# A two-layer graph network on one core: where TensorE waits for partial sums, four byte buffers, and a new seam between two attentions

## The chip, the cores and the metric

One core of a Trainium2 chip runs the whole program. The metric is the device time of one execution in microseconds, the median of several. The kernel before took 1000.22 us (three runs, 1000.07 to 1002.25).

## What is computed

N = 4096 nodes with 128 features each, and a matrix `adj` of 4096 x 4096 float32 (64 MB) that holds zeros and ones. Shortened:

```python
def _gat_layer(h, adj, W, b):
    att = h @ h.T / sqrt(128)
    A = softmax(where(adj > 0, att, -9e15), axis=1)
    A = A * 0.5;  A[d, d] += 0.5
    # the first nf1 rows, nf1 = number of entries in column 0 of adj, become rows of the identity
    return relu(A @ (h @ W.T + b))

h = relu(layernorm(x))
x = x + _gat_layer(_gat_layer(h, adj, W0, b0), adj, W1, b1)
h = relu(layernorm(x))
a_hat = adj + eye;  s = a_hat.sum(1) ** -0.5
x = x + ((a_hat * s[:, None] * s[None, :]) @ h) @ W.T + b
```

So there are two attentions over the same `adj` and then one plain aggregation with it.

## The kernel before, in words

**Units.** The score matrix is symmetric, so only its upper part is computed. It is cut in 8 strips of 512 rows (`b`, 0 to 7) and, within a strip, in units of 256 columns (`u`); strip `b` begins at u = 2b, and v = u - 2b counts its units. The list `SEQ` (L244) has 72 units, g = 0 to 71, and each attention walks it. The first two units of a strip lie on the diagonal. Each later one is in `PAIR` (56 units) and is used twice: for its own strip, and turned for the strip of its columns.

**One unit on the engines** (`first`, L1331 for TensorE, L1061 for VectorE, L668 for ScalarE). TensorE computes the scores of the next unit (`scores`), then the second half of the turned part of the unit before (`mix_turned(g - 1, 1)`), then turns half of this unit's exponentials (`turn_exp`, 4 transposes), then `mix` (L1287: 8 products into `pAcc`), turns the other half, and begins the turned part (`mix_turned(g, 0)`). ScalarE takes the exponential of the scores (L666). VectorE multiplies it by adj (`mask`, L1050), adds the finished turned part of the unit before from the bank `pMisc` to a sum in memory (`keep_first_part`, L1006 to L1022), and masks the two turned halves (`mask_turned`, L1058). Every engine works in the order written here. In the first attention TensorE waits for `part_kept`, the count of `keep_first_part`, right after `turn_exp(g, 0)` and so ahead of `mix` (L1346). In strip 0 it prepares the projected features (`make_feat`) and turns rows of x (`turn_h`) between these two, into `pMisc`; in the unit v = 3 of strips 1 to 6 it turns the new rows of the strip before (`turn_h1`), also into `pMisc`. ScalarE then keeps the high part of such rows (`high_of_x`, L642; `high_of_h1`, L655), VectorE the low part (`low_of_x`, `low_of_h1`), since the scores are made from split rows, three products for one.

**Loading adj.** It is loaded during the first attention only, as 140 loads (`LOADS`, L253): four row loads for every four units (1024 columns each; 512 at the beginning and where a strip begins in the middle), and one column load for each unit in `PAIR`. Load k goes from DRAM into one of 3 float32 chunks; ScalarE casts it to bytes (`cast_adj`, L625) into one of 2 byte buffers `nat`; a DMA transpose on SP (`turn_adj`, L449) puts it into `adjT`, where it stays for the rest of the program. A cast waits for its chunk and for the landing of the transpose that used its byte buffer before. SP issues strictly in order: transpose k, after cast k and after whatever still needs the place in `adjT` (`place_free`, L429), and behind it load k + 3 (L470 to L474). A planner (L280 to L289) gives each unit its casts ahead of time (`casts_at`), after an assumed pace of the units. In a unit ScalarE does the exponential, then a preparation if there is one, then the casts (L669 to L677).

**Epilogue and seam.** After a strip, VectorE adds `pAcc` to the sum of turned parts (`make_rest` has added a tiny term to it), divides, adds, and takes the norms of the new rows (`first_post`, letters A, B, C, M, N, spread over the units of the next strip by `first_post_at`). Between the attentions (L1113 to L1136 on VectorE, L1464 to L1479 on TensorE) lie the epilogue of the last strip, the test of the largest norm (`largest`, `top`, `all_safe`), which decides between two forms of the second attention, the first scores of the second attention (`first_scores`, L1275) and four groups of its features (`make_feat(1, 0)` to `make_feat(1, 3)`).

Of the kernel before, what the change touches and what calls it, by code (L numbers as in the profile page):

```python
# [5 lines left out]
ALU = mybir.AluOpType  # L6
# [17 lines left out]
def build(nc, x, adj, W0, b0, W1, b1, Wg, bg, out):  # L24
# [8 lines left out]
    CHUNKS, NATS = 3, 2  # L33
# [13 lines left out]
    with ExitStack() as ctx:  # L47
# [47 lines left out]
        square, square_at, o = place("square", [P, RT, P], F32, offset=o)  # L95
        feat_total, _, _ = place("feat_total", [P, RT, P], F32, offset=square_at)
# [124 lines left out]
        def feat_bank(L, grp):  # L221
            if L == 0:
                return pMisc[:, :]
            return (pMisc[:, :], pAcc[:, 0, :], pAcc[:, 1, :], pMisc[:, :])[grp] if grp < 4 else (pMisc, pTurn)[grp % 2][:, :]
# [29 lines left out]
        for b, u in SEQ:  # L254
            if u % 4 == 0 or u == 2 * b or (b, u) == (0, 2):
                wide = 2 if u % 4 == 0 and (b, u) != (0, 0) else 1
                LOADS += [("rows", b, tt, u // 2, wide) for tt in range(RT)]
            NEEDS.append(len(LOADS))
            if u >= 2 * b + 2:
                LOADS.append(("cols", b, u, b, 2))  # L260
# [15 lines left out]
        def may_cast(k, g):  # L276

            return all(kk + NATS > k or at + 2 <= g for kk, at in HELD)

        PACE, LEAD = 2.95, 10.0  # L280
        casts_at, spent, k = [], 0.0, 0
        for g, (b, u) in enumerate(SEQ):
            while k < len(LOADS) and may_cast(k, g) and (k < NEEDS[g] + (g in PAIR) or PACE * sum(load[4] / 2 for load in LOADS[:k + 1]) <= spent + LEAD):
                k += 1
# [46 lines left out]

        def rest_of(r):
# [13 lines left out]
        def first_post_at(b, v):  # L346
# [4 lines left out]
            return {4: ("A", "B", "C", "HMN"), 2: ("A", "BCM")}[n][v]  # L351
# [269 lines left out]
        def _(act):  # L621
# [46 lines left out]
            def first():  # L668
                for g, (b, u) in enumerate(SEQ):  # L669
                    act.wait_ge(scores_ready[0], g + 1)  # L670
                    exp_of(0, g)
                    if b == 0 and u % 2 == 0 and u // 2 + 1 < GROUPS:
                        high_of_x(u // 2 + 1)
                    if 0 < b < NB - 1 and u - 2 * b == 3:
                        high_of_h1(b - 1)
                    for k in range(casts_at[g], casts_at[g + 1]):
# [63 lines left out]
        def _(dve):  # L740
# [87 lines left out]
            def epilogue(L, b, step, alone=False):  # L828
# [5 lines left out]
                if step == 0:  # L834
                    if L == 0:
                        wait(dve, h1_turned, b)
                    else:
# [34 lines left out]
            def norms(b, step):  # L872
                if step == 0:
                    dve.wait_ge(epi_step[0], b * EPI[0] + 4)
                    nc.vector.tensor_tensor(square[:, :, :], mixed[:, :, 0:E], mixed[:, :, 0:E], ALU.mult)\
                        .then_inc(epi_step[0], 1)
                else:
                    dve.wait_ge(epi_step[0], b * EPI[0] + 5)
                    nc.vector.tensor_reduce(norm[:, RT * b:RT * (b + 1)], square[:, :, :], AX_X, ALU.add)\
# [181 lines left out]
            def first():  # L1061
                for g, (b, u) in enumerate(SEQ):
# [7 lines left out]
                    if g - 1 in PAIR:  # L1070
                        keep_first_part(g - 1)
                    if g in PAIR:
# [42 lines left out]
            make_rest(last)  # L1115
            norms(last - 1, 1)
            dve.wait_ge(prob_used[0], len(SEQ))
            for letter in "ABC":
                first_post(last, letter)
            norms(last, 0)  # L1120
            keep_feat(1, 0)
            norms(last, 1)
            dve.wait_ge(epi_step[0], NB * EPI[0])
            nc.vector.tensor_reduce(largest[:, :], norm[:, :], AX_X, ALU.max).then_inc(norm_top, 1)
            low_of_h1(last - 1)
            low_of_h1(last)
# [3 lines left out]
            nc.vector.tensor_scalar(all_safe[:, :], top[:, :], SAFE_SCORE / SCALE, None, ALU.is_le).then_inc(range_known, 1)  # L1130
            for grp in range(1, AHEAD):
# [83 lines left out]
        def _(pe):  # L1215
# [16 lines left out]
            def make_feat(L, grp):  # L1232
# [3 lines left out]
                else:  # L1236
                    pe.wait_ge(h1_low, grp + 1)
                    if grp in (1, 2):
                        pe.wait_ge(acc_kept[0], NB)
                    if grp == 3:  # L1240
# [90 lines left out]
            def first():  # L1331
# [4 lines left out]
                for g, (b, u) in enumerate(SEQ):  # L1336
# [7 lines left out]
                    if g in PAIR:  # L1344
                        turn_exp(0, g, 0)
                        wait(pe, part_kept[0], PAIR[g])  # L1346
                    if b == 0:
                        prepare_at(u)
                    if 0 < b < NB - 1 and v == 3:
                        turn_h1(b - 1)  # L1350
                    mix(0, b, u, 1, g, 2 * b)
# [114 lines left out]
            first_scores(0)  # L1466
            turn_h1(NB - 2)
# [3 lines left out]
            make_feat(1, 2)  # L1471
# [3 lines left out]
            pe.wait_ge(feat_ready[1], 1)  # L1475
            nc.tensor.transpose(pMisc[0:1, P:2 * P], largest[:, :], ident[:, :]).then_inc(norm_turned, 1)
            make_feat(1, 3)
# [27 lines left out]
```

## Time and profile before

| | us |
|---|---|
| median of three runs | 1000.22 |
| profiled execution | 1001.33 |
| its span, first to last instruction | 999.2 |
| first attention, strip 0, from its first mix | 123.8 |
| first attention, strips 1 to 6 | 311.7 |
| from mix 70 to the first mix of the second attention | 23.8 |

The profile shows one execution. Its page gives the busy share of each engine and the chain of work that ended last; the views used below are the busy times of stretches, the timeline, which names behind an instruction how long its engine sat idle before it and what ended that, and the waits of single lines. PE is TensorE, PEld its weight loads, DVE VectorE, ACT ScalarE, SPq the queue of SP.

The columns of a row of stretches are: from and to, their length, then the busy time of PE, PEld, DVE, ACT and POOL with the number of instructions in brackets, the share of full clock granted to TensorE, the mean busy share of the 16 DMA engines, and the GB/s that they moved. A row of the timeline gives start, duration, engine, line, operation, what it writes and reads, and in square brackets the idle time of the engine before it with what ended it.

### The profile page before, as it was taken

What the parts mean: (1) busy time and instruction counts of PE and PEld (TensorE: products, weight loads), DVE (VectorE), ACT (ScalarE), POOL (GpSimd) and SP (SyncE); (2) the same over time, 40 slices, a digit from 0 to 9 for tenths busy, and PEclk for the clock granted to TensorE, in tenths of its full rate; (3) what the DMA queues carried; (4) which work ended last, traced back from release to release, by engine and by line L of the source; (5) the groups of instructions that cost most, each with busy time, mean ns of one, the idle gap of its engine ahead of it and who ended that gap; (6) DMA issues with size and microseconds to landing.
All of it is one profiled execution on the core that took longest, in us unless ns stands there. A gap on an engine that the chain in (4) does not pass through costs nothing.

```text
span 999.2 us, 16938 instructions
## 1 busy us (share of the span) xinstructions
PE 952.4 (95%) x6710; PEld 866.8 (87%) x6710; DVE 578.2 (58%) x1153; ACT 403.3 (40%) x713; POOL 62.9 (6%) x65
## 2 busy tenths in 40 slices
PE   6898899999999999988999999999999999999998
PEld 4798799888888888877999999999999999788886
DVE  5455446446546555657455575576666677855453
ACT  3445465555565655531121212121222122486664
POOL 2242200000000000000600000000000000000000
PEclk9999999999999999999899999999999999999999
DMA  7967798986898969820000000000000000310000
GB/s 168 247 177 204 169 231 194 228 213 168 195 236 182 239 157 227 188 54 1 2 1 4 11 12 1 12 12 1 11 12 12 11 22 12 95 43 32 11 22 23
DMA packets 110291, 95.94 MB, mean 96 GB/s; under 512 B 73088, under 2 KB 84096, under 8 KB 110208
## 3 DMA queue, kind: packets, MB, share of 16 engines
q1 hardware_dynamic: 109696, 94.60, 39.0%
q8 instruction: 55, 0.90, 0.4%
q14 instruction: 28, 0.23, 0.1%
q10 hardware_dynamic: 432, 0.20, 0.1%
q0 software_dynamic: 80, 0.02, 0.1%
HBM read 73.81 MB, written 4.19 MB: 78 GB/s over the span
## 4 chain that ended last, share of the span: by engine, by line
PE 74%; DMA 9%; DVE 6%; ACT 5%; issue 4%; SPq 2%; DVEq 0%; POOL 0%; ACTq 0%
PE pAcc L1296 22%; PE pMisc L1380 15%; DMA adjT<-nat 8%; PE pTurn L1367 7%; PE pS L1404 6%; PE pS L1405 6%; PE pS L1219 5%; PE pS L1217 5%; PE pS L1218 5%; ACT nat L637 1%; ACT prob L666 1%; ACT nat L632 1%; DVE prob L1050 1%; DVE spare L1020 1%; SPq L458 1%
## 5 line engine op out<-in xcount | busy, mean ns | idle before, releaser
L1296 PE MATMUL pAcc<-feat,prob 128*128 128x129 f32 x2304 | 292.5, 281 | 13.8 <-DVE part_sums L1021 4.4
L1296 PEld LDWEIGHTS pAcc<-feat,prob 128*128 128x128 f32 x2304 | 273.6, 195 | 30.4 <-DVE part_sums L1021 14.7
L666 ACT ACTIVATE prob<-pS 128x1024 f32<-128x1024 f32 x144 | 146.9, 1020 | 377.7 <-PE pTurn L1367 320.8
L1050 DVE TENSOR_TENSOR prob<-prob,adjT 128x1024 f32<-128x1024 f32 x144 | 177.4, 1232 | 112.9 <-ACT prob L666 74.6
L1367 PE MATMUL pTurn<-ident,prob 128*128 128x128 f32 x896 | 135.2, 274 | 5.2 <-ACT prob L666 5.2
L1217 PE MATMUL pS<-high 128*128 128x512 f32 x288 | 126.4, 439 | 1.5 <-DVE low L765 1.5
L1380 PE MATMUL pMisc<-feat,turned_prob 128*128 128x129 f32 x896 | 118.4, 275 | 0.0
L1380 PEld LDWEIGHTS pMisc<-feat,turned_prob 128*128 128x128 f32 x896 | 113.1, 191 | 4.7 <-DVE tiny_row L826 0.2
L1219 PE MATMUL pS<-high,low 128*128 128x512 f32 x288 | 114.3, 397 | 0.0
L1218 PE MATMUL pS<-low,high 128*128 128x512 f32 x288 | 113.5, 394 | 0.0
L1367 PEld LDWEIGHTS pTurn<-ident,prob 128*128 128x128 f32 x896 | 106.0, 142 | 8.5 <-ACT prob L666 5.5
L1058 DVE TENSOR_TENSOR turned_prob<-pTurn,adjT 128x512 f32<-128x512 f32 x112 | 77.4, 691 | 56.1 <-PE pTurn L1367 54.7
L1404 PE MATMUL pS<-adj_wide,z_high 128*128 128x512 f32 x256 | 102.9, 402 | 2.0 <-DVE adj_wide L1185 2.0
L1058 DVE TENSOR_TENSOR spare<-pTurn,adjT 128x512 f32<-128x512 f32 x88 | 60.7, 690 | 72.9 <-PE pTurn L1367 72.2
L1405 PE MATMUL pS<-adj_wide,z_low 128*128 128x512 f32 x256 | 102.1, 399 | 0.0
L717 ACT ACTIVATE adj_wide<-adjT 128x512 fp32r<-128x512 uint8 x140 | 84.9, 628 | 40.0 <-PE pS L1405 39.9
L632 ACT ACTIVATE nat<-chunk 128x1024 uint8<-128x1024 f32 (+1 forms) x76 | 73.2, 964 | 64.3 <-DMA adjT<-nat 64.3
L1380 PE MATMUL pMisc<-feat,spare 128*128 128x129 f32 x704 | 92.9, 275 | 0.0
L1380 PEld LDWEIGHTS pMisc<-feat,spare 128*128 128x128 f32 x704 | 88.9, 191 | 3.6
L637 ACT ACTIVATE nat<-chunk 128x512 uint8<-128x512 f32 x112 | 69.4, 621 | 46.1 <-DMA adjT<-nat 41.2
L1185 DVE CAST adj_wide<-adjT 128x512 fp32r<-128x512 uint8 x116 | 48.9, 425 | 49.0 <-PE pS L1405 48.9
L1219 PEld LDWEIGHTS pS<-high,low 128*128 128x128 f32 x288 | 54.6, 190 | 12.7
(146 smaller groups left out, 765.8 us busy)
## 6 DMA issues: line engine op xcount, KB each, us to landing
chunk<-in_adj_dram SPq DMA_DIRECT2D x116, 512.0 KB, 4.9
chunk<-in_adj_dram SPq DMA_DIRECT2D x22, 256.0 KB, 3.1
adjT<-nat SPq DMA_TRANSPOSE x132, 3.9
x_in<-in_x_dram SPq DMA_DIRECT2D x8, 256.0 KB, 4.3
x_block<-in_x_dram SPq DMA_DIRECT2D x8, 256.0 KB, 2.7
x_scratch<-mixed SPq DMA_DIRECT2D x8, 256.0 KB, 2.2
x<-x_scratch SPq DMA_DIRECT2D x8, 256.0 KB, 6.3
out_dram<-res SPq DMA_DIRECT2D x7, 256.0 KB, 2.1
```

The lines of the kernel that those rows point to most:

```text
L666: nc.scalar.activation(expo, pS[:, g % 2, :, :], ACT.Exp, scale=SCALE).then_inc(exp_ready[L], 1)
L717: nc.scalar.activation(slot(k).rearrange("p (s i) -> p s i", s=2), adj_tile(b, t), ACT.Copy).then_inc(wide_by_act, 1)
L1050: nc.vector.tensor_tensor(halves(weights), halves(expo), adj_unit(b, u), ALU.mult).then_inc(prob_ready[L], 1)
L1058: nc.vector.tensor_tensor(turned(L, b, k), pTurn[:, :].rearrange("p (c j) -> p c j", c=2), adj_unit(u // 2, 2 * b + k)[:, :, u % 2, :], AL ...
L1217: nc.tensor.matmul(dst, a_high, b_high, start=True, stop=False)
L1218: nc.tensor.matmul(dst, a_high, b_low, start=False, stop=False)
L1219: return nc.tensor.matmul(dst, a_low, b_high, start=False, stop=True)
L1296: mm = nc.tensor.matmul(pAcc[:, t // 2, (t % 2) * W:(t % 2 + 1) * W], prob[:, buf, h, t * P:(t + 1) * P], feat[:, 2 * u + h, :], start=(fi ...
L1367: mm = nc.tensor.transpose(pTurn[:, (2 * c + h) * P:(2 * c + h + 1) * P], prob[:, 0, h, (2 * k + c) * P:(2 * k + c + 1) * P], ident[:, :])
L1380: mm = nc.tensor.matmul(pMisc[:, t * W:(t + 1) * W], turned(L, b, k)[:, c, t * P:(t + 1) * P], feat[:, RT * b + 2 * k + c, :], start=(k == ...
L1404: nc.tensor.matmul(agg_bank(b), z_high[:, t, :], slot(k), start=(t == 0), stop=False)
L1405: nc.tensor.matmul(agg_bank(b), z_low[:, t, :], slot(k), start=False, stop=(t == NJ - 1)).then_inc(adj_used, 1)
```

## The change

- `NATS`: four byte buffers `nat` for two. Their space comes from `square`: the norms now square into `mixed` itself (blocks 0 to 5) or into the block's features (6, 7), and `feat_total` lies in `mixed`. The epilogue's add waits for the norms of the block before.
- TensorE waits for `part_kept` ahead of `mix` only in strip 0 and at v = 3; the wait in `mix_turned(g, 0)` remains.
- The row loads for units 4 to 7 come as two sets of halves (units 4 and 5, then 6 and 7): 144 loads.
- The planner gives a unit at most three casts ahead of need; the first two of a unit come before `high_of_x` and `high_of_h1`.
- The seam: `first_scores(0)` and `turn_h1(6)` stand ahead of the last mix; `make_rest(7)` and B, C of block 6 ahead of the last mask; M, N ahead of the last epilogue; `low_of_h1(6)` first and `low_of_h1(7)` after the range test; `make_feat(1, 2)` behind the transpose of the largest norms; other banks for groups 0 and 2.

```diff
-    CHUNKS, NATS = 3, 2
+    CHUNKS, NATS = 3, 4
...
-            return (pMisc[:, :], pAcc[:, 0, :], pAcc[:, 1, :], pMisc[:, :])[grp] if grp < 4 else (pMisc, pTurn)[grp % 2][:, :]
+            return (pAcc[:, 0, :], pAcc[:, 1, :], pAcc[:, 0, :], pMisc[:, :])[grp] if grp < 4 else (pMisc, pTurn)[grp % 2][:, :]
...
-            if u % 4 == 0 or u == 2 * b or (b, u) == (0, 2):
-                wide = 2 if u % 4 == 0 and (b, u) != (0, 0) else 1
+            if u % 4 == 0 or u == 2 * b or (b == 0 and u in (2, 6)):
+                wide = 2 if u % 4 == 0 and (b > 0 or u >= 8) else 1
...
-            return all(kk + NATS > k or at + 2 <= g for kk, at in HELD)
+            return all(kk + min(CHUNKS, NATS) > k or at + 2 <= g for kk, at in HELD)
...
-            while k < len(LOADS) and may_cast(k, g) and (k < NEEDS[g] + (g in PAIR) or PACE * ...
+            begin = k
+            while k < len(LOADS) and may_cast(k, g) and (k < NEEDS[g] + (g in PAIR) or k < begin + MOST and PACE * ...
...
+        def square_of(b):
+            return mixed[:, :, 0:E] if b < NB - 2 else feat_block(b)[:, :, 0:E]
...
-            return {4: ("A", "B", "C", "HMN"), 2: ("A", "BCM")}[n][v]
+            return {4: ("A", "B", "C", "HMN"), 2: ("ABC", "MN")}[n][v]
...
                     exp_of(0, g)
+                    first_casts = range(casts_at[g], min(casts_at[g + 1], casts_at[g] + FIRST_CASTS))
+                    for k in first_casts:
+                        cast_adj(k)
                     if b == 0 and u % 2 == 0 and u // 2 + 1 < GROUPS:
                         high_of_x(u // 2 + 1)
                     if 0 < b < NB - 1 and u - 2 * b == 3:
                         high_of_h1(b - 1)
-                    for k in range(casts_at[g], casts_at[g + 1]):
+                    for k in range(first_casts.stop, casts_at[g + 1]):
                         cast_adj(k)
...
                         wait(dve, h1_turned, b)
+                        wait(dve, epi_step[0], b * EPI[0])
...
                         keep_first_part(g - 1)
+                    if g == len(SEQ) - 2:
+                        make_rest(NB - 1)
...
-            make_rest(last)
-            norms(last - 1, 1)
+            low_of_h1(last - 1)
             dve.wait_ge(prob_used[0], len(SEQ))
-            for letter in "ABC":
+            for letter in "ABCMN":
                 first_post(last, letter)
-            norms(last, 0)
-            keep_feat(1, 0)
-            norms(last, 1)
             dve.wait_ge(epi_step[0], NB * EPI[0])
             nc.vector.tensor_reduce(largest[:, :], norm[:, :], AX_X, ALU.max).then_inc(norm_top, 1)
-            low_of_h1(last - 1)
-            low_of_h1(last)
+            keep_feat(1, 0)
...
             nc.vector.tensor_scalar(all_safe[:, :], top[:, :], SAFE_SCORE / SCALE, None, ALU.is_le).then_inc(range_known, 1)
+            low_of_h1(last)
...
-                    if grp in (1, 2):
+                    if grp == 0:
                         pe.wait_ge(acc_kept[0], NB)
+                    if grp == 2:
+                        pe.wait_ge(feat_ready[1], 1)
...
                         turn_exp(0, g, 0)
-                        wait(pe, part_kept[0], PAIR[g])
                     if b == 0:
+                        if g in PAIR:
+                            wait(pe, part_kept[0], PAIR[g])
                         prepare_at(u)
                     if 0 < b < NB - 1 and v == 3:
+                        pe.wait_ge(part_kept[0], PAIR[g])
                         turn_h1(b - 1)
+                    if g == len(SEQ) - 1:
+                        pe.wait_ge(exp_ready[0], g)
+                        first_scores(0)
+                        turn_h1(NB - 2)
                     mix(0, b, u, 1, g, 2 * b)
...
-            first_scores(0)
-            turn_h1(NB - 2)
             first_scores(1)
             make_feat(1, 0)
             make_feat(1, 1)
-            make_feat(1, 2)
             pe.wait_ge(h1_low, NB - 1)
             turn_h1(NB - 1)
             pe.wait_ge(norm_top, 1)
-            pe.wait_ge(feat_ready[1], 1)
             nc.tensor.transpose(pMisc[0:1, P:2 * P], largest[:, :], ident[:, :]).then_inc(norm_turned, 1)
+            make_feat(1, 2)
             make_feat(1, 3)
```

## Rows read from the trace of the kernel before

**Rows 1.** The page, part 1: busy us, share of the span, instructions.

```profile
PE 952.4 (95%) x6710; PEld 866.8 (87%) x6710; DVE 578.2 (58%) x1153; ACT 403.3 (40%) x713; POOL 62.9 (6%) x65
```

**Rows 2.** The page, part 4: the chain that ended last, by engine.

```profile
PE 74%; DMA 9%; DVE 6%; ACT 5%; issue 4%; SPq 2%; DVEq 0%; POOL 0%; ACTq 0%
```

**Rows 3.** Stretches: strip 0 from unit 2, strip 1, strips 1-6, seam (columns above).

```profile
32.44:144.74 112.30, 101.31 (x740) 94.01 (x741) 57.20 (x128) 56.67 (x120) 32.50 (x32) 0.95 0.83 198
...
144.74:226.69 81.95, 80.17 (x600) 73.38 (x601) 44.77 (x76) 45.29 (x90) 0.00 (x0) 1.00 0.91 215
144.74:456.43 311.69, 298.79 (x2220) 272.17 (x2221) 174.17 (x300) 164.22 (x329) 0.00 (x0) 1.00 0.80 187
456.43:480.26 23.83, 19.34 (x126) 18.02 (x126) 16.27 (x35) 3.61 (x5) 4.92 (x2) 0.84 0.01 2
```

**Rows 4.** The same view of the second attention's strips 1 to 6.

```profile
573.48:859.83 286.35, 286.15 (x2198) 268.92 (x2197) 191.98 (x365) 58.42 (x61) 6.05 (x6) 1.00 0.04 12
```

**Rows 5.** Timeline, one unit of strip 1: start, us, instruction, [idle before, what ended it].

```profile
164.65 2.05 PE L1296 MATMUL pAcc<-feat,prob 128*128 128x129 f32 x16
...
168.86 1.22 DVE L1050 TENSOR_TENSOR prob<-prob,adjT 128x1024 f32<-128x1024 f32 x1 [0.31 <-ACT prob L666]
...
170.70 0.15 DVE L1021 TENSOR_TENSOR part_sums<-pMisc,part_sums 128x2 f32<-128x2 f32 x1
...
170.90 1.86 PEld L1296 LDWEIGHTS pAcc<-feat,prob 128*128 128x128 f32 x16 [0.38 <-DVE part_sums L1021]
```

**Rows 6.** Timeline, two mixes in a row of the second attention's strip 1.

```profile
603.91 1.95 PE L1296 MATMUL pAcc<-feat,prob 128*128 128x129 f32 x16
...
609.75 1.50 PE L1296 MATMUL pAcc<-feat,prob 128*128 128x129 f32 x12
```

**Rows 7.** The mix's line, strips 1 to 6: what ended its idle time, us, times.

```profile
  DVE part_sums L1021: 19.1, 35
```

**Rows 8.** Timeline, weight loads of `turn_h1` in strip 1.

```profile
158.01 0.42 PEld L1305 LDWEIGHTS pMisc<-ident,mixed 128*128 128x128 f32 x4 [0.39 <-DVE part_sums L1021]
```

**Rows 9.** Timeline of strip 2: a cast, the exponential behind it, a transpose on SP.

```profile
249.47 1.06 ACT L632 ACTIVATE nat<-chunk 128x1024 uint8<-128x1024 f32 x1 [2.49 <-DMA adjT<-nat]
...
250.53 1.00 ACT L666 ACTIVATE prob<-pS 128x1024 f32<-128x1024 f32 x1
250.58 1.19 SPq L458 DMA_TRANSPOSE adjT<-nat  x1
```

**Rows 10.** Column loads of adj, 144 to 230 us, to landing; the fastest 20 us.

```profile
DMA to landing us min/median/max: 3.7/5.0/5.5
...
28.00:48.00 20.00, 16.29 (x121) 14.48 (x119) 8.76 (x20) 10.55 (x20) 6.31 (x6) 1.00 1.03 252
```

**Rows 11.** Strip 0: two units without a stall; three waits in the timeline.

```profile
65.35:79.55 14.20, 13.91 (x111) 12.95 (x110) 8.77 (x22) 6.99 (x13) 6.21 (x6) 1.00 0.70 178
...
47.33 1.23 DVE L1050 TENSOR_TENSOR prob<-prob,adjT 128x1024 f32<-128x1024 f32 x1 [4.09 <-DMA adjT<-nat]
...
96.68 0.60 ACT L642 ACTIVATE high<-pMisc 128x512 fp32r<-128x512 f32 x1 [2.41 <-PE pMisc L1229]
...
106.49 0.63 ACT L637 ACTIVATE nat<-chunk 128x512 uint8<-128x512 f32 x1 [4.30 <-DMA adjT<-nat]
```

**Rows 12.** Timeline, ScalarE ahead of the first casts of unit 0.

```profile
18.30 0.60 ACT L642 ACTIVATE high<-pTurn 128x512 fp32r<-128x512 f32 x1 [3.76 <-PE pTurn L1229]
```

**Rows 13.** The seam: timeline of VectorE and TensorE, and the half-clock stretch.

```profile
463.82 0.69 DVE L848 TENSOR_TENSOR mixed<-pAcc,feat 128x516 f32<-128x516 f32 x1
...
466.86 0.69 DVE L875 TENSOR_TENSOR square<-mixed 128x512 f32<-128x512 f32 x1
...
471.96 0.30 PE L1217 MATMUL pMisc<-W1T_high,high 128*128 128x128 f32 x1 [1.58 <-DVE top L1128]
...
475.11 0.45 PE L1217 MATMUL pMisc<-W1T_high,high 128*128 128x128 f32 x1 [0.98 <-DVE feat L772]
...
472.70:482.90 10.20, 9.22 (x44) 9.06 (x43) 4.29 (x7) 2.05 (x2) 7.28 (x3) 0.50 0.01 2
```

More of the change, by code:

```diff
@@ L94, in build @@
         nat, _, o = place("nat", [P, NATS, CC], U8, offset=o)
-        square, square_at, o = place("square", [P, RT, P], F32, offset=o)
-        feat_total, _, _ = place("feat_total", [P, RT, P], F32, offset=square_at)
+        feat_total, _, _ = place("feat_total", [P, RT, P], F32, offset=mixed_at)
         W1T_high, _, o = place("W1T_high", [P, P], F32R, offset=o)
@@ L276, in may_cast @@
         def may_cast(k, g):
-            return all(kk + NATS > k or at + 2 <= g for kk, at in HELD)
-        PACE, LEAD = 2.95, 10.0
+            return all(kk + min(CHUNKS, NATS) > k or at + 2 <= g for kk, at in HELD)
+        PACE, LEAD, MOST, FIRST_CASTS = 2.95, 10.0, 3, 2
         casts_at, spent, k = [], 0.0, 0
         for g, (b, u) in enumerate(SEQ):
-            while k < len(LOADS) and may_cast(k, g) and (k < NEEDS[g] + (g in PAIR) or PACE * sum(load[4] / 2 for load in LOADS[:k + 1]) <= spent + LEAD):
+            begin = k
+            while k < len(LOADS) and may_cast(k, g) and (k < NEEDS[g] + (g in PAIR) or k < begin + MOST and PACE * sum(load[4] / 2 for load in LOADS[:k + 1]) <= spent + LEAD):
                 k += 1
@@ L874, in norms @@
                     dve.wait_ge(epi_step[0], b * EPI[0] + 4)
-                    nc.vector.tensor_tensor(square[:, :, :], mixed[:, :, 0:E], mixed[:, :, 0:E], ALU.mult)\
+                    nc.vector.tensor_tensor(square_of(b), mixed[:, :, 0:E], mixed[:, :, 0:E], ALU.mult)\
                         .then_inc(epi_step[0], 1)
@@ L878, in norms @@
                     dve.wait_ge(epi_step[0], b * EPI[0] + 5)
-                    nc.vector.tensor_reduce(norm[:, RT * b:RT * (b + 1)], square[:, :, :], AX_X, ALU.add)\
+                    nc.vector.tensor_reduce(norm[:, RT * b:RT * (b + 1)], square_of(b), AX_X, ALU.add)\
                         .then_inc(epi_step[0], 1)
```

## The prediction

> **What bounds the kernel now.** I read the page first: TensorE is busy for 95% of the span [rows 1], so time can be won only where TensorE waits or runs slowly. The chain of waits says how much that is: 74% of it is TensorE itself, and 9%, some 90 us, is DMA of adj [rows 2]. adj is loaded in the first attention alone, so all of that lies before 456 us. Third, the two attentions against each other: they walk the same 72 units in the same order, and the second loads nothing. Strips 1 to 6 take 311.69 us in the first [rows 3] and 286.35 us in the second, where TensorE never stops [rows 4]: 25.3 us too many. Fourth, one unit in the timeline. A unit with a turned part runs for 6.25 us from mix to mix in the first attention [rows 5] and 5.84 us in the second [rows 6]. The difference stands in the row: the mix's weight load waited 0.38 us for `part_sums`, although the mask that the mix reads had been ready earlier. On VectorE `keep_first_part` is queued behind the mask (168.86 + 1.22 = 170.08), so it ends at 170.85. That wait ended the idle time of the mix 35 times, 19.1 us by TensorE and its weight loads together [rows 7].
>
> **Part 1: the wait for partial sums.** It leaves the mix and stays where `pMisc` is written ahead of the mix: all of strip 0, and the unit with v = 3 of each strip (`turn_h1`). The units that lose it are those from v = 4 on: 10, 8, 6, 4 and 2 in strips 1 to 5, none in strip 6: 30. Each gains 6.25 - 5.84 = 0.41 us: **12.3 us**. The wait does not come back later in the unit, since `mix_turned` still has it, but there the second attention has it too and runs at 5.84 [rows 6]. What stays of the 25.3: six `turn_h1`, each 0.42 us of weight loads behind its 0.39 us wait [rows 8], near 5 us, and some 1.7 us at the ends of strips, by the same comparison. So about 6.3 us are left for stalls by loads.
>
> **Part 2: four byte buffers, and casts ahead of split rows.** The rows of strip 2 show such a stall. A cast waited 2.49 us for a transpose to land, because its byte buffer was that of two loads before; the exponential stood behind it on ScalarE and began at 250.53 [rows 9], and TensorE had to wait for that unit's mask. Four buffers remove this wait, not the one for the chunk: three chunks remain, and on SP load k + 3 stands behind transpose k. With two casts ahead of `high_of_h1` ScalarE works while it used to wait for `turn_h1`, so loads start sooner too. Two stalls must stay. In strip 2 SP itself held a transpose until `rest_ready` (issued at 250.58 [rows 9]), with every later load behind it: about 1 us. At the start of strip 7 it is the same with `part_kept`: about 1.7 us. Of 6.3 us I take **3.0 us**; bounds -4 (the faster units run into the loads) and 6.3.
>
> Can the loads follow? Strip 1 moves 215 GB/s over 81.95 us at a DMA share of 0.91 [rows 3]. At 0.41 us less in ten units it needs 215 x 81.95 / 77.9 = 226 GB/s. The best 20 us of the trace moved 252 [rows 10]. The loop of one chunk is cast 1.06, transpose issue 1.19 [rows 9] and load to landing 5.0 (3.7 to 5.5) [rows 10], with 0.3 between them: 7.6 us for three loads, at worst 8.1. The new pace, two loads a unit, allows 3 x 5.84 / 2 = 8.76. The loads can follow, with little to spare.
>
> The Trainium skill speaks against the buffers here: "DMA: Bandwidth & Descriptors", section "Issuing engines are not separate DMA queues", says that all DMAs of a core run on the same 16 engines and interleave. By that rule more transposes in flight only lengthen the loads beside them, and part 2 is worth nothing; the share of 0.91 leans that way, the 252 GB/s against it. No run here shows which holds.
>
> **Part 3: strip 0.** From unit 2's mix on it takes 112.3 us [rows 3]. A pair of units without a stall takes 14.20 us, all preparations and the kept wait included [rows 11]. Its fourteen units are seven pairs, 99.4: 12.9 us of stalls. Three kinds: the mask of unit 4 waited 4.09 us for the wide transposes of rows 4 to 7; a cast waited 4.30 us with the exponential behind it; and ScalarE sat idle 2.41 us for `high_of_x` while a loaded chunk lay ready [all rows 11]. The halves for units 4 to 7 take 4 x 320 KB, five microseconds at 252 GB/s, out of the way of unit 4; the buffers and the cast order act on the others. At the very start ScalarE idles 3.76 us ahead of `high_of_x(1)` [rows 12], and two of the casts behind it now come first, so the first loads into the ring start about 4 us sooner; TensorE gets some 2 us of that. Of 14.9 I take two thirds, **10 us**, as unit 4 and unit 8 still get their last rows only just in time; bounds 4 (halves and start alone) and 15. What it costs: four more transposes on SP, 4 x 1.19 us [rows 9], and four more loads, bounded by as much again: 5 to 10 us of its time; covered as long as casts, not SP, set the pace.
>
> **Part 4: the seam.** From mix 70 to the first mix of the second attention 23.83 us pass [rows 3]. Before: the epilogue's add at 463.82, square at 466.86 [rows 13], then on VectorE `keep_feat`, the norm's sum, `low_of_h1(6)`, with `turn_h1(7)` and the range test behind them, so that `make_feat(1, 4)` began at 475.11, that is 11.29 us after the add [rows 13]. After, from the same add: 3.04 to the square, then VectorE's operations at the square's 0.69 each: square, sum, `keep_feat(1, 0)`, with 0.3 for the largest between (5.5); `make_feat` 2 and 3, which now fill the wait for the range, at 1.3 each (8.1; two took 5.15 us at half clock, 475.11 to 480.26); `keep_feat(1, 3)` and its wait 0.9: 9.0 us, 2.3 less. The add itself: B and C of block 6 move ahead of the last mask, which delays mix 71 by 1.3 us (`first_scores(0)`, moved there, covers 1.4 us of it), but MN alone stands between mask and add, not five operations: 0.4 us less. Together **2.7 us**. Then the clock: TensorE ran at a granted 0.50 (1.2 GHz) for 10.2 us, soon after a gap of 1.58 us ahead of 471.96 [rows 13]. In the new order I work out gaps of 0.7, 0.4 and 1.0 us, apart from each other, and take it that the clock holds; then the 5.15 us are 2.6: **2.5 us**. Bounds of part 4: 0 and 6. The added wait of the epilogue for the norms is VectorE waiting for itself: at most one shortest operation, 0.15 us [rows 5], in each of seven strips; behind it is queued the add that frees `pAcc`. I take nothing for it.
>
> The Trainium skill, "TensorE: Matmul & The Clock Gate", section "What's actually happening", says that the array's default is the throttled clock and that activity releases it. The trace agrees: half clock behind the seam's gaps. Were the new gaps enough for it as well, part 4 would be worth 2.7 us.
>
> **Sum.** 12.3 + 3.0 + 10 + 5.2 = 30.5 us. The profiled execution took 1001.33 us (span 999.2), so 970.8 for such a one; the median of the three runs, 1000.22, becomes **970 us**.
>
> **Rivals.** (A) *The loads take the wait over.* If a chunk's loop grows from 7.6 to 9.4 us, that is to today's three loads in 1.5 units of 6.25 us, then strips 1 to 5 keep their pace and part 1 gives nothing: 3 + 10 + 5.2 = 18, **982 us**. For: the share of 0.91 [rows 3]. Against: 252 GB/s, and 5.0 us for a load [rows 10]. (B) *The clock falls in the seam again*: 2.5 less, **972 us**; for: three gaps remain there; against: none is as long as the 1.58 us [rows 13]. (C) *It doesn't do what it says:* three chunks limit the casts anyhow, so the fourth buffer stays empty and the order is worth nothing; only halves, start, part 1 and the seam's order act: 12.3 + 4 + 2.7 = 19, **981 us**. For: every cast in strip 1 has its own chunk to wait for; against: the byte buffer, not the chunk, held the casts of [rows 9]. (D) *Slower.* Casts now stand ahead of `high_of_x` and `high_of_h1`. A cast that waits for its chunk delays the split rows, then `low`, and TensorE waits for `low` ahead of `mix_turned`. There are 7 + 6 such places; the gain is used up from 30.5 / 13 = 2.3 us a place. If in each a cast waited for a whole load, 5.0 us [rows 10], less the 2.41 us that ScalarE idles there anyhow [rows 11], it is 2.6 x 13 = 34 us: **1004 us**. Against: the planner has these loads begun a unit ahead, and two casts of 1.06 us fit into the idle time.
>
> **How the numbers follow.** The forecast has 0.62, A 0.14, B 0.10, C 0.08, D 0.04, and 0.02 are left for A with C and losses in strip 0, about no change. Range: downward all upper bounds, 12.3 + 6.3 + 15 + 6 = 39.6, so 960; upward 12.3 - 4 + 4 + 0 = 12.3, so 988, which holds A, B and C. About 0.2% is what a measurement of this kernel tells from no change: faster 0.94, same 0.02, slower 0.04.
>
> **What would show it.** Right: mixes of strips 1 to 5 start 5.84 us apart from v = 4 on, with no `part_sums` ahead of them; `high_of_x` and `high_of_h1` begin without idle time; strip 0 takes near 104 us from its unit 2 on; no half clock between mix 70 and the second attention; 18 to 19 us from the one to the other. Wrong: exponentials that begin late behind casts (A), casts that still begin in pairs at landings (C), `low` as what TensorE waits for (D).

## The result and the profile after

The changed kernel took 969.64 us (median of four executions, 969.28 to 970.39), the kernel before 1001.06 beside it: a ratio of 0.9687, 95% interval 0.967 to 0.9703. The forecast was 970. So the total was right; the terms under it were not all right, and the experiments are about them. The profiled execution of after has a span of 968.5 us.

First the page of after: engines (busy us, share of the span, instructions), and the first line of the chain that ended last.

```profile
PE 940.7 (97%) x6710; PEld 863.0 (89%) x6710; DVE 579.8 (60%) x1153; ACT 401.4 (41%) x721; POOL 62.9 (6%) x65
...
PE 78%; DMA 9%; DVE 4%; issue 3%; ACT 3%; SPq 2%; DVEq 0%; ACTq 0%
PE pAcc L1303 24%; PE pMisc L1393 16%; PE pTurn L1380 8%; DMA chunk<-in_adj_dram 7%; PE pS L1417 6%; PE pS L1418 6%; PE pS L1222 5%; PE pS L1224 5%; PE pS L1223 5%; SPq L461 2%; DMA adjT<-nat 1%; ACT nat L640 1%; ACT nat L635 1%; DVE prob L
```

TensorE went from 95% [rows 1] to 97%. The DMA in the chain is still 9% [rows 2], but it is now loads of a chunk (7%), hardly transposes (1%); before, the page put it down to transposes (8%).

Then the stretches of after, the answer to [rows 3]: strip 0 from unit 2, strip 1, strips 1 to 6, the seam, and the first unit of the second attention (columns as there).

```profile
31.96:131.24 99.28, 95.90 (x743) 88.92 (x741) 58.43 (x128) 57.14 (x125) 33.51 (x32) 1.00 0.92 222
131.24:209.04 77.80, 77.47 (x601) 73.11 (x601) 44.72 (x76) 44.38 (x90) 0.00 (x0) 1.00 0.95 227
131.24:429.13 297.89, 292.21 (x2221) 272.96 (x2221) 174.54 (x300) 161.90 (x329) 0.00 (x0) 0.99 0.82 196
429.13:450.00 20.87, 18.70 (x125) 17.17 (x126) 16.45 (x35) 3.60 (x5) 4.81 (x2) 0.88 0.01 2
450.00:458.38 8.38, 8.38 (x47) 7.91 (x48) 3.26 (x3) 1.02 (x1) 7.66 (x7) 0.68 0.01 2
```

Strip 0 from unit 2 went from 112.30 to 99.28. Of these 13.0 us, 7.6 are idle time of TensorE (11.0 before, 3.4 after: length less PE busy), and 5.4 go with its clock: it was granted 0.95 there before and 1.00 after, and the same work takes 95.90 us instead of 101.31. Strip 1 went from 81.95 to 77.80, strips 1 to 6 from 311.69 to 297.89, the seam from 23.83 to 20.87. The granted clock of 0.88 and 0.68 in the last two rows says that TensorE fell to 1.2 GHz in the seam again.

What ended the idle time ahead of the mix in the whole of after (us, times), where [rows 7] has strips 1 to 6 of before:

```profile
  DVE prob L1057: 15.3, 25
  DVE mixed L855: 4.0, 7
  issue: 2.3, 6
  DVE part_sums L1022: 0.4, 1
```

The wait for `part_sums` is gone but for one place in strip 0, and the mixes in strip 1 follow each other at the pace of the second attention [rows 6]. Their weight loads begin at

```profile
144.88 1.86 PEld L1303 LDWEIGHTS pAcc<-feat,prob 128*128 128x128 f32 x16
150.71 1.86 PEld L1303 LDWEIGHTS pAcc<-feat,prob 128*128 128x128 f32 x16
156.54 1.86 PEld L1303 LDWEIGHTS pAcc<-feat,prob 128*128 128x128 f32 x16
162.37 1.86 PEld L1303 LDWEIGHTS pAcc<-feat,prob 128*128 128x128 f32 x16
```

5.83 us apart, with no idle time ahead of them, where [rows 5] has 6.25 and 0.38.

The times of all kernels by stretch, from their profiled executions (us; "tail" is from the last mix to the end of the span):

| kernel | strip 0 from unit 2 | strips 1 to 6 | seam | next unit | tail |
|---|---|---|---|---|---|
| before | 112.3 | 311.7 | 23.8 | 7.1 | 136.0 |
| changed | 99.3 | 297.9 | 20.9 | 8.4 | 134.2 |
| wait put back | 99.5 | 309.0 | 19.7 | 7.9 | 134.7 |
| two buffers | 105.0 | 298.0 | 19.9 | 7.8 | 135.9 |
| three buffers | 99.3 | 298.0 | 19.6 | 8.1 | 134.2 |
| casts behind | 108.9 | 299.1 | 20.4 | 7.3 | 136.0 |
| two buffers, casts behind | 123.1 | 309.2 | 18.9 | 7.1 | 135.7 |
| wide loads | 99.7 | 296.7 | 20.7 | 6.9 | 135.9 |
| old seam | 100.5 | 296.9 | 24.7 | 8.1 | 134.2 |
| before with part 1 | 112.1 | 302.4 | 24.4 | 8.2 | 134.5 |
| seam filled | 99.9 | 297.2 | 18.5 | 5.9 | 135.9 |
| casts later | 97.8 | 293.7 | 21.0 | 8.2 | 134.3 |
| both | 97.8 | 294.8 | 18.5 | 5.9 | 134.3 |
| both, tail filled | 98.5 | 294.3 | 18.5 | 5.8 | 134.2 |

Ratios below are to the kernel before on the same chip; a thousandth is 1 us. They carry some 0.002 of uncertainty each, so the stretches of the table say where, the ratios how much. A stretch is that of one execution, and the executions of a kernel differ: the profiled one of "two buffers, casts behind" was the slowest of ten, 5.4 us above their median.

### The profile page after: what moved, and what is told of

It is laid out like the page before. It is cut to its first block, busy times and chain, and to the rows that moved or that the text cites. A ratio compares the mean times of both kernels' runs of the same rounds, so it can differ in the third digit from the quotient of the medians.

```text
span 968.5 us, 16929 instructions
## 1 busy us (share of the span) xinstructions
PE 940.7 (97%) x6710; PEld 863.0 (89%) x6710; DVE 579.8 (60%) x1153; ACT 401.4 (41%) x721; POOL 62.9 (6%) x65
## 4 chain that ended last, share of the span: by engine, by line
PE 78%; DMA 9%; DVE 4%; issue 3%; ACT 3%; SPq 2%; DVEq 0%; ACTq 0%
PE pAcc L1303 24%; PE pMisc L1393 16%; PE pTurn L1380 8%; DMA chunk<-in_adj_dram 7%; PE pS L1417 6%; PE pS L1418 6%; PE pS L1222 5%; PE pS L1224 5%; PE pS L1223 5%; SPq L461 2%; DMA adjT<-nat 1%; ACT nat L640 1%; ACT nat L635 1%; DVE prob L1057 1%; PE pMisc L1402 1%
## 5 line engine op out<-in xcount | busy, mean ns | idle before, releaser
L669 ACT ACTIVATE prob<-pS 128x1024 f32<-128x1024 f32 x144 | 147.2, 1022 | 426.5 <-PE pTurn L1380 365.1
L1303 PE MATMUL pAcc<-feat,prob 128*128 128x129 f32 x2304 | 289.4, 279 | 6.8 <-DVE mixed L855 4.0
L1303 PEld LDWEIGHTS pAcc<-feat,prob 128*128 128x128 f32 x2304 | 273.3, 194 | 16.6 <-DVE prob L1057 12.7
L723 ACT ACTIVATE adj_wide<-adjT 128x512 fp32r<-128x512 uint8 x140 | 84.2, 627 | 37.8 <-PE pS L1418 37.7
L1224 PEld LDWEIGHTS pS<-high,low 128*128 128x128 f32 x288 | 54.8, 190 | 12.9
```

Source lines behind the costliest of these rows:

```text
L669: nc.scalar.activation(expo, pS[:, g % 2, :, :], ACT.Exp, scale=SCALE).then_inc(exp_ready[L], 1)
L723: nc.scalar.activation(slot(k).rearrange("p (s i) -> p s i", s=2), adj_tile(b, t), ACT.Copy).then_inc(wide_by_act, 1)
L1224: return nc.tensor.matmul(dst, a_low, b_high, start=False, stop=True)
L1303: mm = nc.tensor.matmul(pAcc[:, t // 2, (t % 2) * W:(t % 2 + 1) * W], prob[:, buf, h, t * P:(t + 1) * P], feat[:, 2 * u + h, :], start=(fi ...
```

## The experiments

**The wait for partial sums, put back and alone.** The first kernel is the changed one with part 1 undone, the second the one before with part 1 alone:

```diff
                     if g in PAIR:
                         turn_exp(0, g, 0)
+                        wait(pe, part_kept[0], PAIR[g])
                     if b == 0:
-                        if g in PAIR:
-                            wait(pe, part_kept[0], PAIR[g])
                         prepare_at(u)
                     if 0 < b < NB - 1 and v == 3:
-                        pe.wait_ge(part_kept[0], PAIR[g])
                         turn_h1(b - 1)
```

> The changed kernel (969.6 us) with part 1 alone undone: every mix with a turned part waits for the partial sums again. My theory: the wait alone costs what it gained, 30 units x 0.41 = 12.3 us, so 982 us, units with v = 4 and later 6.25 us from mix to mix instead of 5.83. Rival: the buffers and the cast order have already taken the slack, so the loads set the pace of some of these units and the wait costs only part of it, under 9 us, below 979.

Measured: 0.9802 (0.978 to 0.9823), so 11.5 us more than as changed. The mix's idle time by cause there:

```profile
  DVE part_sums L1028: 12.7, 30
```

Thirty waits, 12.7 us: the count and the size of part 1. By the table strips 1 to 6 lose 11.1 us, all else stays. The theory stands.

> The kernel before with part 1 alone: the wait for partial sums leaves the mix, two byte buffers and the old order of casts stay. Theory: 12.3 us less, a ratio of 0.9877, since the loads can follow (7.6 us for the loop of a chunk, 8.76 allowed). Rival A: the loads set the pace of strips 1 to 5 without the buffers, and part 1 alone gives under 6 us: above 0.994.

Measured: 0.9947 (0.9926 to 0.9969), 5.3 us. Its profiled execution, whose other stretches differ little from before, shows 9.3 us in strips 1 to 6 (311.7 to 302.4); the rest of the difference is the spread of this kernel, whose executions lie between 990.6 and 998.1. By either number part 1 alone is worth less than the 11 to 12 us that its removal costs: without the buffers and the new order the faster units run into late loads now and then, and rival A has a part of the truth. Strip 1 still keeps the pace there (78.4 us, 77.8 as changed); strip 2 (69.9 against 67.6) and strip 4 (45.6 against 43.0) don't.

**Buffers and cast order, each undone, and both.** Two buffers used (the four stay allocated), or the casts behind the split rows:

```diff
-    CHUNKS, NATS = 3, 4
+    CHUNKS, NATS = 3, 2
...
-        PACE, LEAD, MOST, FIRST_CASTS = 2.95, 10.0, 3, 2
+        PACE, LEAD, MOST, FIRST_CASTS = 2.95, 10.0, 3, 0
```

> The changed kernel with two byte buffers used instead of four, the planner's hold following the smaller number. My theory: the cast waits again for the transpose of two loads before, which returns most of what strip 0 won beyond halves and start (6 us of my 10) and some of strips 1 to 6: 975 to 979. Rival C: in the trace of the changed kernel casts start 0.02 us after their chunk has landed, so three chunks limit them, and two buffers more are worth nothing: 969 to 970.5.

Measured: 0.9767 (0.9741 to 0.9793), 8.0 us. Strip 0 loses 5.7 us, strips 1 to 6 nothing; the rest is no more than the interval leaves open.

> The changed kernel with all casts behind the split rows, as before. My theory: ScalarE idles again ahead of high_of_x and high_of_h1 (2.41 us at unit 4 before), the loads start later, and strip 0 loses some 3 us, strips 1 to 6 some 1 us: 973 to 974. Rival C: the chunks limit, so the order is worth nothing: 969 to 970.5. Rival D, as far as it is left: the casts ahead delay the split rows, and the time falls below 969.

Measured: 0.9816 (0.9792 to 0.984), 12.9 us, three times what I expected. 9.6 us of it are in strip 0.

> The changed kernel with three byte buffers used instead of four; the planner's order of casts is the same. Rival C of the prediction: three chunks limit the casts, so the fourth buffer is worth nothing: a ratio of 0.9687, and strip 0 takes 99.3 us from unit 2. The other theory: the fourth matters as the third did; two buffers gave 0.9767, so three give some 0.972, and strip 0 some 102 us from unit 2.

Measured (`NATS = 3`): 0.9675 (0.9643 to 0.9707), no different from four, and strip 0 takes the same 99.3 us.

> The changed kernel with two byte buffers used and the casts behind the split rows; wait, halves and seam stay as changed. Alone, two buffers gave a ratio of 0.9767 (8.0 us more than 0.9687) and the order undone 0.9816 (12.9 us). If they act apart the sum is 20.9 us: 0.990. If either does part of the other's work: near what the parts were costed at, 13 to 17 us, 0.982 to 0.986. In strips 1 to 6 the traces give 298.0 us with two buffers, 299.1 with the old order, 297.9 as changed and 302.4 with part 1 alone; if one of the two suffices there, this kernel shows 302.

Measured: 0.9977 (0.9957 to 0.9996): 29 us lost, more than the sum of 20.9, and nearly all of the change's gain, with part 1, the halves and the new seam still in. Neither of my cases held: not "apart", and not "either does part of the other's work" in the sense of a smaller sum. With either one kept, most of the gain stays; without both it is gone, in strip 0 (123.1 us) and in strips 1 to 6 (309.2). Strip 0 from unit 2 with two buffers, with the casts behind, and with both undone:

```profile
29.47:134.43 104.96, 96.44 (x742) 88.96 (x741) 58.06 (x128) 58.33 (x129) 33.04 (x32) 1.00 0.92 216
```

```profile
31.70:140.60 108.90, 99.59 (x740) 92.25 (x741) 57.10 (x128) 56.26 (x126) 33.52 (x32) 0.97 0.85 206
```

```profile
31.59:154.66 123.07, 105.75 (x743) 97.67 (x741) 57.19 (x128) 57.52 (x129) 32.98 (x32) 0.92 0.76 182
```

Against as changed (3.4 us idle, 95.9 busy) TensorE idles 5.1, 5.9 and 13.9 us longer, and is busy 0.5, 3.7 and 9.9 us longer with the same work, at a granted clock of 1.00, 0.97 and 0.92. So of the 8.5 us by which the third loss exceeds the sum of the first two, 2.9 are waits and 5.6 longer work at the lower clock: in these executions most of the surplus is the half clock that comes with the stalls.

The mechanism can be read from ScalarE's groups in strip 0 from unit 2 on (busy us, mean ns, then idle time ahead and what ended it). As changed:

```profile
L635 ACT ACTIVATE nat<-chunk 128x1024 uint8<-128x1024 f32 (+1 forms) x22 | 18.9, 859 | 9.6 <-DMA chunk<-in_adj_dram 9.3
L640 ACT ACTIVATE nat<-chunk 128x512 uint8<-128x512 f32 x30 | 18.6, 621 | 12.2 <-DMA chunk<-in_adj_dram 12.1
L669 ACT ACTIVATE prob<-pS 128x1024 f32<-128x1024 f32 x15 | 15.3, 1018 | 16.9 <-PE pTurn L1380 16.6 <-DVE prob L1057 0.3
...
L645 ACT ACTIVATE high<-pMisc 128x512 fp32r<-128x512 f32 x6 | 3.5, 590 | 5.8 <-PE pMisc L1234 5.8
```

With the casts behind:

```profile
L635 ACT ACTIVATE nat<-chunk 128x512 uint8<-128x512 f32 (+1 forms) x24 | 20.1, 839 | 18.8 <-DMA chunk<-in_adj_dram 18.7
L640 ACT ACTIVATE nat<-chunk 128x512 uint8<-128x512 f32 x30 | 18.6, 621 | 19.1 <-DMA chunk<-in_adj_dram 19.1
L669 ACT ACTIVATE prob<-pS 128x1024 f32<-128x1024 f32 x14 | 14.1, 1008 | 0.1
...
L645 ACT ACTIVATE high<-pMisc 128x512 fp32r<-128x512 f32 x5 | 3.0, 597 | 14.7 <-PE pMisc L1234 14.7
```

With two buffers and the casts behind:

```profile
L635 ACT ACTIVATE nat<-chunk 128x512 uint8<-128x512 f32 (+1 forms) x24 | 20.1, 838 | 21.4 <-DMA adjT<-nat 21.4
L640 ACT ACTIVATE nat<-chunk 128x512 uint8<-128x512 f32 x30 | 18.6, 622 | 23.7 <-DMA adjT<-nat 23.7
L669 ACT ACTIVATE prob<-pS 128x1024 f32<-128x1024 f32 x15 | 15.1, 1008 | 5.4 <-PE pTurn L1380 5.4
...
L645 ACT ACTIVATE high<-pMisc 128x512 fp32r<-128x512 f32 x6 | 3.6, 597 | 18.6 <-PE pMisc L1234 18.6
```

The line to read is the exponential's, L669. As changed, ScalarE is ahead: it waits 16.6 us for TensorE to hand it work. With the casts behind it waits 0.1 us, so it is late in every unit, and TensorE waits, mostly not for it directly: 5.6 of its 9.3 us of idle time lie ahead of `turn_h`, for the partial sums, which VectorE makes behind the mask of the late exponential. ScalarE's time went into `high_of_x` (14.7 instead of 5.8) and into chunks (37.8 instead of 21.4). That their loads came later because the casts ahead of them did follows from SP's order; no run shows it apart. With two buffers besides, the casts wait 45.1 us, for transposes. There the sum of the exponential's line does not tell by itself: it waits 5.4 us, all in three units of fifteen, and is late in the others; TensorE waits 7.9 us for it directly.

What stays open: this last kernel takes longer in strip 0 than the kernel before (112.3), 6.3 us by idle time and 4.4 by the clock, and in strips 1 to 6 longer than part 1 alone (302.4). It differs from that one by the halves, the limit of three casts a unit, the epilogue's added wait and the seam. Which of these costs it, and how much of it is this one execution, was not separated.

**Wide loads for units 4 to 7 again.**

```diff
-            if u % 4 == 0 or u == 2 * b or (b == 0 and u in (2, 6)):
-                wide = 2 if u % 4 == 0 and (b > 0 or u >= 8) else 1
+            if u % 4 == 0 or u == 2 * b or (b, u) == (0, 2):
+                wide = 2 if u % 4 == 0 and (b, u) != (0, 0) else 1
```

> The changed kernel with wide loads for units 4 to 7 of strip 0 as before (four loads of 512 KB instead of eight of 256 KB). My theory: the mask of unit 4 waits again for the wide transposes (4.09 us before); the four buffers and the earlier start take part of it, so 2 to 4 us: 971.5 to 973.5. Rival: with four buffers and casts that come first the wide ones are in time as well, and the halves are worth nothing or cost their four further transposes: 968 to 970.

Measured: 0.9688 (0.9656 to 0.972), no difference, and strip 0 takes 99.7 us. The rival stands: with casts first and more buffers the wide loads are in time as well.

**The seam in its old order, and filled.** The first kernel has TensorE's and VectorE's operations and banks of the seam as before. The second lets TensorE work where it waits:

```diff
             make_feat(1, 3)
+            pe.wait_ge(feat_ready[1], 2)
+            idle_work(pAcc[:, 1, 0:P], 9)     # 9 x matmul(dst, high[:, 0:P], high[:, 0:P])
             pe.wait_ge(feat_ones, 2)
```

> The changed kernel with the seam in its old order (the operations between the last units and the second attention on TensorE and VectorE, and their banks); all else stays. The two traces show 23.83 us before and 20.87 us after from mix 70 to the first mix of the second attention, and the next unit 7.11 before and 8.38 after. By that the new order is worth 3.0 - 1.3 = 1.7 us: a ratio to the kernel before of 0.9704 instead of 0.9687. Rival: the new order is worth what I predicted for it, 2.7 us, or nothing beside the clock: 0.9714, or 0.9687.

Measured: 0.9742 (0.9723 to 0.976), 5.5 us, more than any of the cases. Seam and next unit take 32.8 us there, 29.3 as changed: 3.6 us by the traces, which the interval allows. Of these, 2.6 us are idle time of TensorE (4.8 against 2.2), near the 2.7 predicted for the order, and 1.0 us is the clock.

> The changed kernel with nine short multiplications (0.11 us each) whose result is not used, in the 0.98 us in which TensorE waits at the end of the seam. Theory: the gap is what the half clock at 445.08 follows; with it filled the granted clock stays at 1.0, make_feat 4 and 5 take 2.6 instead of 5.15 us, the next unit 7.1 instead of 8.4: 3.8 us less, a ratio of 0.9649 instead of 0.9687. Rival: the clock falls for the shorter gaps ahead of it too (0.42 us at 440.69), or for something else, and the work added is lost: 0.9687 to 0.9697.

Measured: 0.966 (0.9641 to 0.9679), 2.7 us. In after, these rows of TensorE end the seam:

```profile
441.11 0.30 PE L1222 MATMUL pAcc<-W1T_high,high 128*128 128x128 f32 x1 [0.42 <-DVE feat L778]
...
443.70 0.27 PE L1224 MATMUL pMisc<-W1T_high,low 128*128 128x128 f32 x1
444.95 0.33 PE L1222 MATMUL pMisc<-W1T_high,high 128*128 128x128 f32 x1 [0.98 <-DVE feat L778]
445.09 0.42 PE L1223 MATMUL pMisc<-W1T_low,high 128*128 128x128 f32 x1
```

A matmul of 0.27 us becomes one of 0.42 right behind the gap of 0.98 us. With the gap filled the two stretches, seam and next unit, are

```profile
426.77:445.29 18.52, 17.33 (x134) 15.83 (x135) 16.12 (x35) 2.86 (x5) 2.47 (x2) 1.00 0.01 2
445.29:451.14 5.85, 5.85 (x48) 5.59 (x48) 2.81 (x4) 1.78 (x2) 5.66 (x3) 1.00 0.01 3
```

with the full clock in both: 2.35 and 2.5 us less, 4.9 together. The two profiled spans differ by 5.4 us (968.5 to 963.1), although the tail is 1.7 us longer in this one, since the clock fell there (below). The 2.7 us are a difference of two ratios of 0.002 uncertainty each, which doesn't contradict the 4.9; that the clock fell in the tail of the other executions too is possible and not shown. The theory stands for the seam.

**The last casts later.** Before mix 66 the trace of after has a new stall. ScalarE and TensorE there:

```profile
397.23 0.62 ACT L635 ACTIVATE nat<-chunk 128x512 uint8<-128x512 f32 x1
...
402.03 0.63 ACT L635 ACTIVATE nat<-chunk 128x512 uint8<-128x512 f32 x1 [4.08 <-DMA chunk<-in_adj_dram]
...
404.03 0.63 ACT L635 ACTIVATE nat<-chunk 128x512 uint8<-128x512 f32 x1 [1.28 <-DMA chunk<-in_adj_dram]
...
404.66 1.00 ACT L669 ACTIVATE prob<-pS 128x1024 f32<-128x1024 f32 x1
```

```profile
399.63 1.95 PE L1303 MATMUL pAcc<-feat,prob 128*128 128x129 f32 x16
407.87 3.50 PE L1303 MATMUL pAcc<-feat,prob 128*128 128x129 f32 x16 [2.68 <-DVE mixed L855]
```

VectorE and SP:

```profile
405.89 1.23 DVE L1057 TENSOR_TENSOR prob<-prob,adjT 128x1024 f32<-128x1024 f32 x1 [3.15 <-ACT prob L669]
407.04 0.69 DVE L855 TENSOR_TENSOR mixed<-pAcc,feat 128x516 f32<-128x516 f32 x1
```

```profile
397.67 1.21 SPq L461 DMA_TRANSPOSE adjT<-nat  x1
398.93 0.58 SPq L427 DMA_DIRECT2D chunk<-in_adj_dram  x1
```

Casts 141 and 142 stood ahead of the exponential of unit 66 and waited for loads that SP had issued late, at 398.93 and 400.85: a transpose ahead of them was held until the rest of strip 6 was made. The mask of unit 66 waited for the exponential, the epilogue's add (`mixed`, which empties `pAcc`) stood behind the mask, and the mix waited for the add. It came 2.68 us late and ran mostly at half the clock (3.50 us for sixteen matmuls instead of 2.02).

```diff
         casts_at.append(len(LOADS))
+        casts_at[66], casts_at[68] = 141, 143
```

> The changed kernel with the last four casts one unit later: 141 and 142 behind the exponential of unit 66, 143 behind that of unit 68. Theory: the 2.68 us wait ahead of mix 66, and the half clock behind it, come from a ScalarE that stands at two casts whose chunks have not landed, with the exponential behind them; both go, 4.3 us less, a ratio of 0.9644 instead of 0.9687, and no half clock near 407. Rival: the loads themselves are late there, a transpose being held until the rest of strip 6 is made; then strip 7's rows come later and the wait moves to mix 67 to 70: 0.967 to 0.969.

Measured: 0.9646 (0.9628 to 0.9663), 4.1 us. Strips 5 and 6 lose 4.0 us of their time, and mix 66 there:

```profile
401.80 1.02 ACT L670 ACTIVATE prob<-pS 128x1024 f32<-128x1024 f32 x1 [4.19 <-PE pTurn L1381]
402.72 0.62 ACT L636 ACTIVATE nat<-chunk 128x512 uint8<-128x512 f32 x1
...
405.04 2.02 PE L1304 MATMUL pAcc<-feat,prob 128*128 128x129 f32 x16 [0.18 <-DVE mixed L856]
```

The same loads, but the exponential no longer stands behind them, and the wait did not come back later. The theory stands; it was the order, not the loads. The half clock is not a fixed part of the stall, though. Seven profiles have mix 66 come 2.05 to 2.87 us late; the clock fell behind it in three of them (as changed, wait put back, three buffers) and not in the other four, and where it didn't (wide loads, old seam, seam filled) strips 5 and 6 take 3.0 to 3.3 us more than here, not 4.0.

**Both, and the tail filled as well.** Both edits together, and besides fifteen short matmuls with unused result behind the last mix:

```diff
                 pe.wait_ge(exp_ready[1], len(SEQ))
+                idle_work(pTurn[:, 0:P], 15, z_high[:, 0, :])
                 last_layer(SOON)
```

> The changed kernel with both: the seam's wait filled and the last four casts later. Each alone gave a ratio of 0.9660 and 0.9646 against 0.9687 of the changed kernel. If the two causes are apart the gains add: 0.9687 - 0.0027 - 0.0041 = 0.9619, some 962 us, with no half clock near 400 nor between 430 and 455. If the clock is what both gain by and falls elsewhere instead: 0.964 or above.

Measured: 0.9622 (0.9602 to 0.9643), 962.5 us: the gains add, as expected. Its ratio is the lowest of the three; the interval overlaps that of "casts later" (0.9628 to 0.9663), and by the table the seam and the unit behind it are 4.8 us shorter than there.

> The kernel with both, and besides fifteen short multiplications (0.11 us each) whose result is not used in the 2.0 us in which TensorE waits behind its last mix. Theory: where the granted clock falls to 0.5 for 3.4 us behind that gap it is for the gap; the traces show it in before, two buffers, casts behind, wide and seam filled, and not in the changed kernel; filled, it falls in no run, and the time is 1.8 us below that of both in runs where it fell there, 1 us in the median, and every run shows a clock of 0.997 or more. Rival: the gap has no part in it, and the time is that of both or up to 0.2 us above.

Measured: 0.9618 (0.9594 to 0.9643). That is no difference from both, and one of its executions, unprofiled, still had a mean clock of 0.993 and took 965.8 us. In the profiled ones the clock held in the tail with the gap filled and without. So the tail is not settled.

## Why the prediction was right, and where it was not

**Total.** 30.5 us were forecast; the two profiled spans differ by 30.7. By stretches: strip 0 from its first mix -13.65 (forecast 10), strips 1 to 6 -13.8 (15.3), seam -3.0 (5.2), the unit behind it +1.3 (not in the sum), the tail -1.8 (not in the sum). The misses cancel: that the total came out to 0.2 us is luck.

**Part 1** was right in its count, its size (6.25 to 5.83 us a unit; 11.1 us by the trace when undone) and its condition: strip 1 moves 227 GB/s at a share of 0.95, where I had asked for 226, and a load still lands in 4.9 us at the median. What the prediction lacked is that this rests on part 2: alone it gave 5 to 9 us.

**Part 2** came out at 2.7 us (13.8 less 11.1) against 3.0, for a wrong reason. I had put the stall at the start of strip 7 at 1.7 us, as before. In the new plan it stands ahead of mix 66 and costs 4.0 us by the strips, 3.0 to 3.3 in the profiles in which the clock held; the rest gained that much more. The planner lets casts run `min(CHUNKS, NATS)` loads past a held one, three where it was two, and so unit 65 got three casts instead of two (the limit of three casts a unit gives it the same three as none). With two buffers used, where it is two again, mix 66 waits 1.14 us. The hold in strip 2 stayed, as foreseen: one mix comes 0.6 us late there (at 241.09). The "loads can follow" sum looked at the mean pace; the stall came from where a single cast stood in ScalarE's order.

**Part 3** was the largest miss: 13.0 us from unit 2 on, the whole 12.9 us of stalls that I had counted, where I took two thirds. What I had called stalls was 7.6 us of waits and 5.4 us of half clock; the 0.95 stood in [rows 3], and the prediction made no use of it. The step that failed is "unit 4 and unit 8 still get their last rows only just in time", and with it the lower bound, "halves and start alone" at 4: the halves were worth nothing here, and the order of casts, from which I expected 3 us in the end, was worth most. `high_of_x`, which was to begin without idle time, still waits 5.8 us. The start was worth 0.6 us in this execution instead of 2, because the first mix ran at the lower clock:

```profile
21.12 3.81 PE L1303 MATMUL pAcc<-feat,prob 128*128 128x129 f32 x16 [0.54 <-DVE prob L1057]
```

With wide loads the same mix took 2.05 us, and the first two units 8.9 us instead of 10.8.

**Part 4**: the work on the order was right (TensorE's idle time in the seam fell from 4.5 to 2.2 us), the clock was not. With the clock held (seam filled) the seam takes 18.52 us, within the 18 to 19 that I named. As changed the clock fell behind gaps of 0.42 and 0.98 us. The step that failed is "take it that the clock holds", argued from no gap being as long as the 1.58 us of [rows 13]. Rival B happened, and its price was too low: 2.5 us for the seam, but the half clock reaches into the next unit and costs 2.5 there too.

**Rivals.** A holds in part, where the buffers are absent. C was right on the buffer (the fourth is worth nothing, casts start when their chunk lands) and wrong on the order. D's sign was wrong: casts ahead of the split rows did not delay them (ScalarE idles 5.8 us for them, 14.7 with the casts behind); casts behind them cost 12.9 us.

**The rule on DMA.** Two buffers and four show the same median for a load, 4.9 us, and 3.8 against 4.0 for a transpose. With two buffers the page of the profile has

```profile
chunk<-in_adj_dram SPq DMA_DIRECT2D x112, 512.0 KB, 4.9
...
adjT<-nat SPq DMA_TRANSPOSE x136, 3.8
```

The Trainium skill, "DMA: Bandwidth & Descriptors", section "Issuing engines are not separate DMA queues", says that all DMAs of a core share the 16 engines. The trace does not contradict that, but what I drew from it, that more transposes in flight only lengthen the loads, it does not show: going from two buffers to four was worth 8.0 us, with loads no longer than before.

## What to carry to other kernels

An in-order engine that feeds loads and also does work on the critical path is priced by the order of its queue, not by its busy share: look, unit by unit, at whether the critical operation waits for its producer (ahead) or never waits (late). Put the operations that free a load ring ahead of those that wait for another engine, but never let one whose data is still in flight stand ahead of the critical one. Two measures against the same stall are not costed by undoing one at a time: each alone cost 8 and 13 us here, both 29. And a stall is not only its wait: 5.4 of the 13.0 us that strip 0 gained were TensorE's clock.

## What the hardware showed that I had not expected

The clock falls behind short gaps, and not always behind the same one. In all eight profiles with the new seam unfilled TensorE ran at half clock in it, behind gaps of at most 0.98 us in after; in the three with the gap filled it did not. Behind the last mix it waits 2.0 us in each of the thirteen profiles in which that wait isn't filled, and the clock fell there in six of them. In after the matmuls behind that gap take 0.40 us and stay there; with the seam filled they go to 0.63:

```profile
838.39 0.47 PE L1417 MATMUL pS<-adj_wide,z_high 128*128 128x512 f32 x1 [2.01 <-DVE adj_wide L1190]
838.70 0.40 PE L1418 MATMUL pS<-adj_wide,z_low 128*128 128x512 f32 x1
```

```profile
831.28 0.48 PE L1417 MATMUL pS<-adj_wide,z_high 128*128 128x512 f32 x1 [2.02 <-DVE adj_wide L1190]
...
832.51 0.63 PE L1417 MATMUL pS<-adj_wide,z_high 128*128 128x512 f32 x1
```

The same code behind the same gap differs by 1.7 us. Ahead of mix 66 it is the same: seven gaps of 2.05 to 2.87 us, and half clock behind three of them: the two longest, and one of 2.12 us, shorter than three behind which the clock held (2.30 to 2.50 us). The Trainium skill, "TensorE: Matmul & The Clock Gate", section "What's actually happening", says that activity releases the throttle; that agrees with the filled seam, but the length of a gap alone did not tell here whether the clock would fall.
